# Attention and routed experts on one core: list bases summed by TensorE, blocks without GpSimd's drain, first and last octets reordered

## The chip, the cores and the metric

The kernel runs on one core of a Trainium2 chip. The core has five engines with their own instruction streams: TensorE (PE; its weight loads are PEld), VectorE (DVE), ScalarE (ACT), GpSimd (POOL) and SyncE (SP), which wait for one another by semaphores. The metric is device time in microseconds (us) of one execution.

## The reference

The input x is 128 graphs of 128 nodes with 128 features. First comes graph attention: each row is normalised over its features, Wh = norm(x) @ W, a score s1[i] + s2[j] goes through a leaky ReLU, is masked by the adjacency, softmaxed over j, and the result is added to x:

```
e = s1[:, :, None] + s2[:, None, :]
e = where(adj == 0, -inf, where(e >= 0, e, 0.2 * e))
x1 = x + softmax(e) @ Wh
```

Then a mixture of 8 experts: the logits are norm(x1) @ Wr + br, the two best experts of each token get weights p / (p1 + p2), each chosen expert applies its scale and shift to norm(x1), a layer 128 to 512 with an exact gelu and a layer 512 to 128, and x1 plus the weighted sum of the two is the output.

## The kernel before, in words

The kernel has two blocks, each with one stream per engine; all engines meet at a block's end.

**First block (lines 979 to 1074).** The graphs are worked in 16 octets of 8 (NO is 16, j is an octet). An iteration i runs parts of several octets: the front of octet i+1 (normalise, transpose, scores, Wh), the softmax of octet i, the attention product and the residual of octet i-1, the router's logits and choice of octet i-2, and the ranks and places of octet i-3. The order on each engine is written out by hand: pe_iteration, act_iteration and dve_iteration call the parts in turn, i from -3 to 18. On VectorE some parts are generators that alternate() interleaves, one instruction of each in turn; the small instructions of a part depend on each other, and chain.follow() waits for the last one marked.

A token's row is written to a list of its expert. Its place in the list is a running base (base, one number for each of 8 experts and of first and second choices) plus its rank among the tokens of the octet. "hot" marks the choices; pe_ranks multiplies it by a triangular matrix and by ones and so counts in PSUM (rank_m) the tokens ahead of each, with a last column group for the octet's total. dve_place adds base to all ranks (place, L720), adds the totals to base (L725, which raises rank_read), picks the places by hot (chosen, L728; L733). The rows go out by 8 indirect DMAs of GpSimd for each octet (scatter_rows, L120). The choice forms gap, the difference of the two best logits, and "sign" from which expert has the lower number (L702); their product (L707) goes to ScalarE's two exponentials.

The experts' weights are split into a high and a low part in the same block: ScalarE forms high parts (act_highs2 for W2, act_highs1 for W1), VectorE low parts (dve_lows2, dve_lows1), and TensorE forms a bias of each expert by products of one column (pe_bias, 64 matmul records). HIGHS2 and LOWS2 say which experts in which iteration; W1's parts and the biases all stand at iteration NO or NO+1. When the last places are there, VectorE plans the tiles (dve_plan, which begins with tails, L754), SyncE fills the lists' ends with zeros (zero_tail, L115), loads the first weights and waits until the fills have landed.

**Second block (lines 1303 to 1403).** 76 tiles of 512 rows, 38 of first and 38 of second choices, pass through two layers in split precision: rows are loaded by SyncE, transposed by TensorE, multiplied (L1139, L1151), and scattered by GpSimd, at the end into the output (L1226). SyncE's first work there is a wait for all scatters of the first block and two loads of rows (L1248); GpSimd's last is a wait for all its scatters.

## Time and profile before

| what | value |
|---|---|
| time, median of 3 runs (range) | 831.06 us (828.99 to 832.2) |
| the profiled execution, its span | 830.32 us, 828.4 us |
| busy over the span: PE, DVE, ACT, POOL | 88%, 80%, 72%, 53% |
| mean granted TensorE clock | 0.94 |

The span runs from the first to the last instruction of the kernel; the execution's own time is 1.9 us longer. The shares are means over two blocks with different limits, so each stretch is read by itself. A granted clock of 1.00 is 2.4 GHz, of 0.50 is 1.2 GHz.

### The profile page before, as it was taken

To read this page: it belongs to the slowest core of one execution; us is meant where nothing else is said; L and a number is where in the kernel's file an instruction comes from. 1 tells how busy PE (TensorE), PEld (TensorE's weight loads), DVE (VectorE), ACT (ScalarE), POOL (GpSimd) and SP (SyncE) were. 2 spreads that over 40 slices of the span, in tenths; PEclk is the share of its full clock that TensorE was granted. 3 is DMA by queue.
4 is the path that set the end of the run, shared out by engine and by line. 5 is a ranking of instruction groups with operands and counts; after the bars stand their busy time and mean duration, and the time that the engine had idled before them with its cause. 6 is when DMAs were issued, how large, how long until landed. Compare 5 with 4: busy or idle time off the path is not lost.

```text
span 828.4 us, 19393 instructions
## 1 busy us (share of the span) xinstructions
PE 729.1 (88%) x4145; PEld 608.8 (73%) x4145; DVE 665.7 (80%) x2519; ACT 592.5 (72%) x1269; POOL 437.3 (53%) x462
## 2 busy tenths in 40 slices
PE   4889989998969039899999999999999999999990
PEld 3678877887869027777888788778888888888870
DVE  6799999999977827687888887778888788887870
ACT  4989898998962037677777777778777777777750
POOL 0004646555554702455566666566665666666663
PEclk9899999999975559999999999999999999999995
DMA  9602425222221766866757776796684646454410
GB/s 257 190 27 78 136 98 161 99 74 85 73 85 59 235 222 183 239 200 202 240 157 234 223 237 223 256 305 218 196 270 150 207 144 216 120 194 132 137 52 18
DMA packets 98783, 137.28 MB, mean 166 GB/s; under 512 B 11349, under 2 KB 79503, under 8 KB 98720
## 3 DMA queue, kind: packets, MB, share of 16 engines
q1 hardware_dynamic: 78848, 93.57, 37.0%
q0 software_dynamic: 18304, 42.39, 14.6%
q10 hardware_dynamic: 1568, 0.63, 0.3%
q8 instruction: 21, 0.34, 0.2%
q14 instruction: 42, 0.34, 0.2%
HBM read 53.19 MB, written 55.57 MB: 131 GB/s over the span
## 4 chain that ended last, share of the span: by engine, by line
PE 44%; DMA 5%; SPq 4%; issue 4%; DVE 2%; POOL 2%; ACT 1%; ACTq 0%; POOLq 0%; DVEq 0%
PE ps_l L1139 19%; PE ps_l L1151 19%; PE ps_x L1128 3%; DMA xs<-first_rows 3%; PE ps_y L1160 3%; DMA second_rows<-xs 2%; POOL out L1226 1%; SPq L1256 1%; SPq L1255 1%; SPq L1239 1%; DVE xs L1218 1%; SPq L108 1%; DMA xs<-second_rows 1%; DVE hs L1208 1%; DVE hs L1200 0%
## 5 line engine op out<-in xcount | busy, mean ns | idle before, releaser
L1139 PE MATMUL ps_l<-xT,w1c 128*128 128x512 f32 x912 | 244.5, 404 | 2.4 <-DVE xT L1193 1.5
L1151 PE MATMUL ps_l<-hs,w2c 128*128 128x512 f32 x912 | 229.3, 400 | 0.0
L1232 POOL DMA_INDIRECT second_rows<-xs x152 | 153.6, 1010 | 133.8 <-DVE xs L1218 97.0
L1208 DVE TENSOR_TENSOR hs<-hf,hs 128x512 fp32r<-128x512 f32 x304 | 211.4, 700 | 11.2 <-ACT hs L1180 3.0
L1173 ACT ACTIVATE hf<-ps_l,bias 128x512 f32<-128x512 f32 x304 | 196.0, 689 | 22.8 <-issue 8.0
L120 POOL DMA_INDIRECT first_rows<-stage x128 | 124.3, 971 | 159.0 <-DVE stage L733 123.0
L1226 POOL DMA_INDIRECT out<-xs x152 | 155.1, 1020 | 86.3 <-DVE xs L1218 48.9
L1139 PEld LDWEIGHTS ps_l<-xT,w1c 128*128 128x128 f32 x912 | 166.7, 190 | 36.9 <-issue 3.2
L1151 PEld LDWEIGHTS ps_l<-hs,w2c 128*128 128x128 f32 x912 | 165.8, 188 | 32.8
L1200 DVE CAST hs<-hf 128x512 fp32r<-128x512 f32 x152 | 76.0, 500 | 81.9 <-ACT hf L1173 79.9
L1186 ACT ACTIVATE yT<-ps_l,bias 128x512 f32<-128x512 f32 x76 | 52.4, 690 | 101.3 <-PE ps_l L1151 101.3
L1180 ACT CAST hs<-hf 128x512 fp32r<-128x512 f32 x152 | 94.5, 622 | 4.8
L1218 DVE SCALAR_TENSOR_TENSOR xs<-ps_y,xs 128x128 f32<-128x128 f32 x304 | 84.9, 340 | 0.0
L1128 PE MATMUL ps_x<-ident,xs 128*128 128x128 f32 x304 | 46.8, 277 | 34.8 <-DMA xs<-first_rows 34.3
L1128 PEld LDWEIGHTS ps_x<-ident,xs 128*128 128x128 f32 x304 | 37.9, 143 | 47.8 <-DMA xs<-first_rows 37.7
L1193 DVE TENSOR_TENSOR xT<-ps_x,xT 128x512 fp32r<-128x512 f32 x76 | 52.0, 684 | 15.6 <-ACT xT L1167 15.6
L452 ACT ACTIVATE xn<-tok,shift,root 128x128 f32<-128x128 f32 x128 | 52.4, 488 | 3.9 <-DVE shift L622 3.9
L424 ACT ACTIVATE ex<-ex,nbig 128x128 f32<-128x128 f32 x128 | 50.1, 404 | 0.0
L360 PEld LDWEIGHTS ps_u<-a1rep,xnT 128*128 128x128 f32 x256 | 36.4, 205 | 18.1 <-issue 18.1
L1167 ACT CAST xT<-ps_x 128x512 fp32r<-128x512 f32 x76 | 44.1, 581 | 7.4 <-PE ps_x L1128 7.4
L1160 PE MATMUL ps_y<-ident,yT 128*128 128x128 f32 x304 | 45.6, 272 | 1.8 <-ACT yT L1186 1.8
L1160 PEld LDWEIGHTS ps_y<-ident,yT 128*128 128x128 f32 x304 | 37.7, 140 | 12.7 <-ACT yT L1186 2.6
(151 smaller groups left out, 973.3 us busy)
## 6 DMA issues: line engine op xcount, KB each, us to landing
xs<-first_rows SPq DMA_DIRECT2D x38, 520.0 KB
xs<-second_rows SPq DMA_DIRECT2D x38, 516.0 KB
w1c<-w1s SPq DMA_DIRECT2D x31, 512.0 KB
w2c<-w2s SPq DMA_DIRECT2D x31, 512.0 KB
tok<-in_x SPq DMA_DIRECT2D x15, 512.0 KB, 3.9
first_rows<-zeros SPq DMA_DIRECT2D x8, 520.0 KB, 6.0
second_rows<-zeros SPq DMA_DIRECT2D x8, 516.0 KB, 4.8
second_rows<-xs POOLq DMA_INDIRECT x152
```

The costliest lines, as they stand in the source:

```text
L120: nc.gpsimd.indirect_dma_start(out=firsts_dram, out_offset=bass.IndirectOffsetOnAxis(ap=stage[r][:, b, SLOT1:SLOT1 + 1].bitcast(I32), axis=0),
L1128: last = nc.tensor.transpose(ps_x[:, c, :], xs[q][:, c, XH - 1:XH - 1 + D], ident[:])
L1139: last = nc.tensor.matmul(ps_l1[c][:], w1c[r][:, a, c * P:(c + 1) * P], xT[r][:, b, :], start=(n == 0), stop=(n == 2))
L1151: last = nc.tensor.matmul(ps_l2[:], w2c[r][:, a, c * D:(c + 1) * D], hs[r][:, b, c, :], start=(c == 0 and n == 0), stop=(c == HC - 1 and n ...
L1160: last = nc.tensor.transpose(ps_y[:, c, :], yT[:, c * P:(c + 1) * P], ident[:])
L1173: nc.scalar.activation(hf[c][:], ps_l1[c][:], ACT.Gelu, bias=biases[:, ds(column + c, 1)]).then_inc(gelu_ok, 1)
L1180: nc.scalar.copy(hs[q % 2][:, 0, c, :], hf[c][:]).then_inc(acthigh_ok, 1)
L1200: nc.vector.tensor_copy(hs[q % 2][:, 0, c, :], hf[c][:]).then_inc(high_ok, 1)
L1208: nc.vector.tensor_tensor(hs[q % 2][:, 1, c, :], hf[c][:], hs[q % 2][:, 0, c, :].bitcast(F32), ALU.subtract).then_inc(low_ok, 1)
L1218: last = nc.vector.scalar_tensor_tensor(held, ps_y[:, c, :], xs[q][:, c, weight:weight + 1], held, ALU.mult, ALU.add)
L1226: nc.gpsimd.indirect_dma_start(out=out_rows, out_offset=bass.IndirectOffsetOnAxis(ap=xs[q][:, c, ID - 1:ID].bitcast(I32), axis=0), in_=xs[ ...
L1232: nc.gpsimd.indirect_dma_start(out=seconds_dram, out_offset=bass.IndirectOffsetOnAxis(ap=xs[q][:, c, 0:1].bitcast(I32), axis=0), in_=xs[q] ...
```

## The change

- pe_ranks begins with one more product, of the identity with base (f32, repeated over the 9 column groups), so that rank_m holds places and new bases; it also waits for rank_read of the octet before. dve_place loses "place"; "chosen" reads rank_m, and base is copied from its last group.
- "sign" goes: gap times (lower - 0.5) is formed in one instruction, and the exponentials scale by 2 and -2.
- Both blocks are opened with no_gpsimd_drain=True.
- First octets: the normalisation of octet 1 on ScalarE moves from iteration 0 into iteration -1; W2's high parts move one iteration later, its low parts are formed two at a time in iterations 1 to 4 instead of four in each of 0 and 1.
- Last octets: in iteration NO the attention product of octet 15 is first on TensorE; biases and W1's high parts are split over iterations NO-1 and NO; W1's low parts over NO+1 (behind the places) and NO+2 (with the bias sum, ahead of the places).

```diff
@@ -212,10 +212,9 @@
             picks = sb("picks", [P, 2, OCT])
             ends2 = sb("ends2", [P, 2, OCT])
             lower = sb("lower", [P, OCT])
-            sign = sb("sign", [P, OCT])
+            halfgap = sb("halfgap", [P, OCT])
             hot = sb("hot", [P, OCT + 1, 2, E], BF16)
             base = sb("base", [P, 2, E])
-            place = sb("place", [P, OCT, 2 * E])
             chosen = sb("chosen", [P, OCT, 2 * E])
             gap = sb("gap", [P, OCT])
             egap = sb("egap", [P, OCT, 2])
@@ -265,7 +264,6 @@
             root_step = sem("root_step")
             choice_step = sem("choice_step")
             place_step = sem("place_step")
-            place_ok = sem("place_ok")
             id_ok = sem("id_ok")
             base_ok = sem("base_ok")
             plan_step = sem("plan_step")
@@ -392,7 +390,13 @@
 
 
                 pe.wait_ge(both_ok, j + 1)
-                nc.tensor.matmul(rank_m, tri[:], hot[:], start=True, stop=False)
+                if j >= 1:
+                    pe.wait_ge(rank_read, j)
+                else:
+                    pe.wait_ge(base_ok, 1)
+                nc.tensor.matmul(rank_m, ident[:], base[:].rearrange("p l e -> p (l e)").unsqueeze(1).to_broadcast(
+                    [P, OCT + 1, 2 * E]), start=True, stop=False)
+                nc.tensor.matmul(rank_m, tri[:], hot[:], start=False, stop=False)
                 for s in range(1, OCT + 1):
                     last = nc.tensor.matmul(rank_m[:, s * 2 * E:], ones[:], hot[:, 0:OCT + 1 - s], start=False,
                                             stop=(s == OCT))
@@ -440,8 +444,8 @@
 
             def act_gap(act, j):
                 act.wait_ge(gap_ok, j + 1)
-                for l, sign_of in enumerate((1.0, -1.0)):
-                    last = nc.scalar.activation(egap[:, :, l], gap[:], ACT.Exp, scale=sign_of)
+                for l, sign_of in enumerate((2.0, -2.0)):
+                    last = nc.scalar.activation(egap[:, :, l], halfgap[:], ACT.Exp, scale=sign_of)
                 last.then_inc(egap_ok, 1)
 
             def act_norm1(act, j, r, h):
@@ -699,12 +703,9 @@
                                         ranked[:].unsqueeze(1).unsqueeze(1).to_broadcast([P, OCT, 2, E]),
                                         ALU.is_equal).then_inc(both_ok, 1)
                 yield True
-                chain.mark(nc.vector.tensor_scalar(sign[:], lower[:], 2.0, -1.0, ALU.mult, ALU.add))
-                yield True
-                chain.follow()
                 if j >= 1:
                     dve.wait_ge(egap_ok, j)
-                nc.vector.tensor_tensor(gap[:], gap[:], sign[:], ALU.mult).then_inc(gap_ok, 1)
+                nc.vector.scalar_tensor_tensor(halfgap[:], lower[:], -0.5, gap[:], ALU.add, ALU.mult).then_inc(gap_ok, 1)
                 yield True
 
             def dve_place(dve, j):
@@ -717,16 +718,12 @@
                 chain.mark(nc.vector.reciprocal(stage[r][:, :, SLOT2 + 1:WB + 1:WB - SLOT2 - 1], share[:]))
                 yield True
                 dve.wait_ge(rank_ps, j + 1)
-                nc.vector.tensor_tensor(place[:], rank_m[:, 0:2 * OCT * E].rearrange("p (b l) -> p b l", l=2 * E),
-                                        base[:].rearrange("p l e -> p (l e)").unsqueeze(1).to_broadcast([P, OCT, 2 * E]),
-                                        ALU.add).then_inc(place_ok, 1)
-                yield True
-                dve.wait_ge(place_ok, j + 1)
-                nc.vector.tensor_tensor(base[:].rearrange("p l e -> p (l e)"), base[:].rearrange("p l e -> p (l e)"),
-                                        rank_m[:, 2 * OCT * E:], ALU.add).then_inc(rank_read, 1)
-                yield True
-                chain.mark(nc.vector.tensor_tensor(chosen[:], hot[:, 0:OCT].rearrange("p b l e -> p b (l e)"), place[:],
+                chain.mark(nc.vector.tensor_tensor(chosen[:], hot[:, 0:OCT].rearrange("p b l e -> p b (l e)"),
+                                                   rank_m[:, 0:2 * OCT * E].rearrange("p (b l) -> p b l", l=2 * E),
                                                    ALU.mult))
+                yield True
+                nc.vector.tensor_copy(base[:].rearrange("p l e -> p (l e)"),
+                                      rank_m[:, 2 * OCT * E:]).then_inc(rank_read, 1)
                 yield True
                 chain.follow()
                 with nc.allow_low_precision(reason="one term of each sum is not zero, a whole number below 2^24"):
@@ -862,8 +859,8 @@
                                         ALU.add).then_inc(bias_ok, 1)
                 dve.wait_ge(bias_ok, 2)
 
-            def dve_lows1(dve):
-                for e in range(E):
+            def dve_lows1(dve, experts):
+                for e in experts:
                     dve.wait_ge(high1, e + 1)
                     dve.wait_ge(b1_ps, e + 1)
                     nc.vector.scalar_tensor_tensor(w1s[:, e, 1, :], raw1[:, e, :], cols[:, LG + e:LG + e + 1],
@@ -877,18 +874,23 @@
                                             ALU.subtract).then_inc(low2, 1)
                     yield True
 
-            HIGHS2 = {-1: range(0, E // 2), 0: range(E // 2, E)}
-            LOWS2 = {0: range(0, E // 2), 1: range(E // 2, E)}
+            HIGHS2 = {0: range(0, E // 2), 1: range(E // 2, E)}
+            LOWS2 = {1: range(0, 2), 2: range(2, 4), 3: range(4, 6), 4: range(6, E)}
+            BIASES = {NO - 1: range(0, E // 2), NO: range(E // 2, E)}
+            HIGHS1 = {NO - 1: range(0, 6), NO: range(6, E)}
+            LOWS1 = {NO + 1: range(0, 6), NO + 2: range(6, E)}
 
             def has(j):
                 return 0 <= j < NO
 
             def pe_iteration(pe, i, r):
+                if i == NO:
+                    pe_attend(pe, i - 1, 1 - r)
                 if has(i - 3):
                     pe_ranks(pe, i - 3)
                 if has(i - 2):
                     pe_xhT(pe, i - 2)
-                if has(i - 1):
+                if has(i - 1) and i < NO:
                     pe_attend(pe, i - 1, 1 - r)
                 if has(i + 1):
                     pe_xnT(pe, i + 1, 0)
@@ -903,19 +905,19 @@
                     pe_front(pe, i + 1, 1)
                 if i == -2:
                     pe_columns(pe)
-                if i == NO:
-                    for e in range(E):
-                        pe_bias(pe, e)
+                for e in BIASES.get(i, ()):
+                    pe_bias(pe, e)
 
             def act_iteration(act, i, r):
                 if has(i - 3):
                     act_gap(act, i - 3)
-                if has(i + 1):
+                if has(i + 1) and i != 0:
                     act_norm1(act, i + 1, 1 - r, 0)
                 if has(i - 2):
                     act_xhT(act, i - 2)
+                if has(i + 1) and i != 0:
+                    act_norm1(act, i + 1, 1 - r, 1)
                 if has(i + 1):
-                    act_norm1(act, i + 1, 1 - r, 1)
                     act_xnT(act, i + 1, 0)
                 if has(i):
                     act_exp(act, i, 0)
@@ -923,9 +925,8 @@
                     act_xnT(act, i + 1, 1)
                 if has(i):
                     act_exp(act, i, 1)
-                if i == NO:
-                    for e in range(E):
-                        act_highs1(act, e)
+                if i == -1:
+                    act_norm1(act, 1, r, 0)
                 for e in HIGHS2.get(i, ()):
                     act_highs2(act, e)
                 if has(i + 1):
@@ -933,8 +934,12 @@
                     act_wh(act, i + 1, 1 - r, 0)
                 if has(i):
                     act_prT(act, i)
+                for e in HIGHS1.get(i, ()):
+                    act_highs1(act, e)
                 if has(i - 1):
                     act_norm2(act, i - 1, r)
+                if i == -1:
+                    act_norm1(act, 1, r, 1)
                 if has(i + 1):
                     act_relu(act, i + 1, 1)
                     act_wh(act, i + 1, 1 - r, 1)
@@ -946,15 +951,17 @@
                     dve_scores(dve, i)
                 elif has(i - 1):
                     dve_last_sums(dve, i - 1)
-                if i == NO + 1:
-                    dve_lows1(dve)
-                    dve_bias(dve)
                 streams = []
                 if has(i - 1):
                     streams.append(dve_residual(dve, i - 1, r))
                 if has(i - 3):
                     streams.append(dve_place(dve, i - 3))
+                if i == NO + 2:
+                    dve_lows1(dve, LOWS1[i])
+                    dve_bias(dve)
                 alternate(*streams)
+                if i == NO + 1:
+                    dve_lows1(dve, LOWS1[i])
                 streams = []
                 if has(i + 3) and i >= 0:
                     streams.append(dve_moments1(dve, i + 3, 1 - r))
@@ -976,7 +983,7 @@
                 for i in range(-3, NO + 3):
                     iteration(i, i % 2)
 
-            with nc.Block() as block:
+            with nc.Block(no_gpsimd_drain=True) as block:
                 @block.sync
                 def _(sp):
                     sp.dma_start(adjs[:], adj).then_inc(small_in, 16)
@@ -1300,7 +1307,7 @@
             def present(t, low, high=NT):
                 return not isinstance(t, int) or low <= t < high
 
-            with nc.Block() as block:
+            with nc.Block(no_gpsimd_drain=True) as block:
                 @block.gpsimd
                 def _(pool):
                     def step_of(t, q, turn, second):
```

## Rows read from the trace of the kernel before

**Rows 1.** Stretches: us, busy us of PE PEld DVE ACT POOL, clock, DMA share

```profile
818.90:828.38 9.48, 0.00 (x0) 0.00 (x0) 0.00 (x0) 0.00 (x0) 0.00 (x0) 0.50 0.00 0
102.00:116.00 14.00, 12.90 (x105) 11.25 (x104) 13.78 (x94) 12.79 (x40) 7.79 (x10) 1.00 0.35 116
...
252.00:263.00 11.00, 11.00 (x54) 11.00 (x53) 10.61 (x50) 1.84 (x6) 7.21 (x8) 0.50 0.28 99
280.00:296.50 16.50, 0.00 (x0) 0.00 (x0) 8.71 (x24) 0.64 (x1) 6.75 (x7) 0.50 1.02 346
```

**Rows 2.** Line of the second block: duration ns min/median/max, start us

```profile
L1303 POOLq DRAIN  x1: 9216/9216/9216, 818.9 to 818.9; - x1
```

**Rows 3.** Line of the first block, as before

```profile
L979 POOLq DRAIN  x1: 16479/16479/16479, 279.1 to 279.1; - x1
...
L979 SPq DRAIN  x1: 7/7/7, 294.0 to 294.0; - x1
```

**Rows 4.** Chain of waits, start of the second block: start us, us, what

```profile
297.01 3.69 DMA xs<-first_rows
```

**Rows 5.** DMA issues from 276 to 290: count, KB each, us to landing

```profile
first_rows<-zeros SPq DMA_DIRECT2D x7, 520.0 KB, 6.0
```

**Rows 6.** Timeline of VectorE, usual octets: start us, us, engine line op

```profile
103.21 0.29 DVE L698 TENSOR_TENSOR hot<-ends,ranked 128x128 bf16<-128x128 f32 x1
...
117.30 0.29 DVE L698 TENSOR_TENSOR hot<-ends,ranked 128x128 bf16<-128x128 f32 x1
...
174.79 0.17 DVE L702 TENSOR_SCALAR sign<-lower 128x8 f32<-128x8 f32 x1
174.99 0.17 DVE L707 TENSOR_TENSOR gap<-gap,sign 128x8 f32<-128x8 f32 x1
...
179.28 0.28 DVE L720 TENSOR_TENSOR place<-ps_m,base 128x128 f32<-128x128 f32 x1
179.48 0.34 DVE L540 SCALAR_TENSOR_TENSOR stage<-ps_h,rden,tok 128x128 f32<-128x128 f32 x1
...
180.08 0.28 DVE L728 TENSOR_TENSOR chosen<-hot,place 128x128 f32<-128x128 bf16 x1
```

**Rows 7.** Timeline of TensorE, usual octet; in brackets idle before and releaser

```profile
173.90 1.06 PE L366 MATMUL ps_wh<-gw,xnT 128*128 128x128 f32 x8
...
176.24 1.09 PE L323 MATMUL ps_t<-ident,stage 128*128 128x128 f32 x8 [0.80 <-DVE stage L644]
```

**Rows 8.** Timeline of ScalarE, first octets

```profile
21.72 3.19 ACT L452 ACTIVATE xn<-tok,shift,root 128x128 f32<-128x128 f32 x8
...
28.84 2.17 ACT L837 CAST w2s<-w2s 128x512 fp32r<-128x512 f32 x4
```

**Rows 9.** Timeline of VectorE, first octets

```profile
16.08 0.17 DVE L622 SCALAR_TENSOR_TENSOR shift<-mean,root 128x8 f32<-128x8 f32 x1
...
39.51 0.69 DVE L876 TENSOR_TENSOR w2s<-w2s 128x512 fp32r<-128x512 f32 x1
40.12 0.29 DVE L557 BATCH_NORM_STATS2 bn<-tok 128x6 f32<-128x128 f32 x1
...
49.71 2.16 DVE L540 SCALAR_TENSOR_TENSOR stage<-ps_h,rden,tok 128x128 f32<-128x128 f32 x8
...
92.89 0.35 DVE L540 SCALAR_TENSOR_TENSOR stage<-ps_h,rden,tok 128x128 f32<-128x128 f32 x1
```

**Rows 10.** Waits of VectorE from 40 to 90: us in total, times, longest

```profile
DVE stage L540 <- PE ps_h L387: 1.8, 2, 1.1
```

**Rows 11.** Timeline of TensorE, last octets

```profile
241.75 0.30 PE L395 MATMUL ps_m<-hot,tri 128*128 128x144 bf16 x1 [4.49 <-DVE hot L698]
...
250.79 12.78 PE L825 MATMUL ps_wh<-cols,w1s 128*128 128x1 f32 x64
```

**Rows 12.** Timeline of VectorE, last octets

```profile
247.31 0.35 DVE L540 SCALAR_TENSOR_TENSOR stage<-ps_h,rden,tok 128x128 f32<-128x128 f32 x1 [3.77 <-PE ps_h L387]
...
269.43 0.23 DVE L657 TENSOR_TENSOR lg<-ps_m,ratio 128x64 f32<-128x64 f32 x1 [3.43 <-PE ps_m L346]
```

More of the change, by code:

```diff
@@ L719, in dve_place @@
                 dve.wait_ge(rank_ps, j + 1)
[L720 to L722 removed]
+                chain.mark(nc.vector.tensor_tensor(chosen[:], hot[:, 0:OCT].rearrange("p b l e -> p b (l e)"),
+                                                   rank_m[:, 0:2 * OCT * E].rearrange("p (b l) -> p b l", l=2 * E),
+                                                   ALU.mult))
                 yield True
[L724 to L729 removed]
+                nc.vector.tensor_copy(base[:].rearrange("p l e -> p (l e)"),
+                                      rank_m[:, 2 * OCT * E:]).then_inc(rank_read, 1)
                 yield True
```

1 line of the change is left out of this document (removed).

## The prediction

> **What bounds the kernel now.** I read the windows by stage first [rows 1], then the two block ends, then the engines inside the first block. The profiled execution took 830.32 us, its span 828.4. The first block runs to 295.8 us, the second to 818.9, and then come 9.48 us in which no engine and no DMA is busy. The row of the last block's line says what fills them: GpSimd's drain, which starts at 818.9 and takes 9.216 us [rows 2]. At the end of the first block GpSimd's drain ends at 295.6 and SyncE's, the next latest, at 294.0 [rows 3].
>
> Inside the first block a usual octet is set by VectorE: of 14.00 us it is busy 13.78, TensorE 12.90, ScalarE 12.79, at the full clock of 2.4 GHz [rows 1]; and "hot" stands 14.09 us behind "hot" of the octet before, 103.21 to 117.30 [rows 6]. Where octets begin and end this isn't so. Until the first octets are through, ScalarE and TensorE hold VectorE up; in the last two VectorE waits 3.77 us for the attention product of octet 15 and 3.43 us for its logits [rows 12]. The second block is TensorE's stage, and the change touches nothing in it but its end.
>
> **Last drain.** What remains at 818.9 is GpSimd's drain alone, 9.2 us. Every scatter into the output has been waited for before it starts, so without it the block's last barrier can pass at once: -9.2. What the drain does, and whether something after the span (1.9 us of the execution lie around it) would have to wait for the same work, isn't to be seen here; so the bounds are 0 and 9.2. I take 9.2, as no queue moves a byte in these microseconds [rows 1].
> The Trainium skill speaks against this: "Runtime: NRT & Kernel Launch", The ~15µs preamble/postamble breakdown, puts a barrier that waits for all engines and a reset of the DMA rings behind each kernel. By it work still pending in GpSimd would only move behind the span and the sum would be 9.2 us higher; no row of this trace shows that stretch.
>
> **Middle drain.** The barrier then waits for SyncE at 294.0, at most 1.6 us earlier. What starts there is the load of the first tile, 3.69 us in free queues [rows 4]; from 280 to 296.5 the DMA engines are all busy [rows 1], and the zero fills of that stretch need 6.0 us to land [rows 5]. A load moved into the last 1.1 us of that crowd wins 1.6 at best and loses 0.7 (6.0 - 3.69 - 1.6) at worst. I take -1.0, nearer to the free load, as most of its life lies past 296.5.
>
> **VectorE in a usual octet.** Two instructions go: the sign (174.79 to the next at 174.99, 0.20 us) and the sum of places (179.28 to 179.48, 0.20) [rows 6]. The fused half gap costs what the product did; the copy of the bases costs what their sum did; the product "chosen" now reads PSUM. The row of "place" that reads PSUM lasts 0.28 us, that of "chosen" from SBUF also 0.28 [rows 6], so I add nothing for it. So 0.40 us go, 14.09 becomes 13.69.
> The Trainium skill ("VectorE: DVE Perf Modes", The TRN2 errata) charges 62 cycles more for a PSUM source; by that the sum would be some 1 us higher over 16 octets, an estimate from that page; the two rows don't bear it out.
>
> **TensorE in a usual octet.** It gains one f32 product of the identity with 144 columns, two passes. One pass of 128 columns costs 1.06/8 = 0.13 us [rows 7], so 0.27; the bounds are 0.2 and, at half clock, 0.6. It stands behind the wait for "hot" and ahead of the ranks, and the transposes queue behind it. There TensorE waits 0.80 us for VectorE's normalised rows [rows 7]; 0.20 of that goes with the sign and 0.27 with the product, 0.3 is left. Its other wait, for the bases, has ended before: VectorE writes the bases of one octet ahead of the next one's "hot". Over an octet TensorE's slack shrinks from 14.09 - 12.90 = 1.2 to 0.5 us. If that cover is gone, as after a half-clock window, each 0.27 is paid in full.
> From the sixth iteration to the thirteenth there are 8 octets: -3.2. In the two that follow (no statistics of new octets) TensorE is itself the last: +0.5. One half-clock window, such as stretches an octet here and there, costs VectorE 0.6 us more than before, as the slack is smaller. Sum -2.1, bounds 0 and -6.4 (16 x 0.40).
>
> **First octets.** ScalarE has no gap from 21.72, where it normalises octet 1 (3.19 us), to the end of the casts at 28.84 + 2.17 [rows 8]. Now it does this work while octet 0 is under way: the first half can start when VectorE has the root, 16.08 + 0.17 [rows 9], the second half follows before 20.4, and octet 0 is delayed by at most 0.4, which its waits for TensorE take up. So octet 1's transposes are copied at 21.75 instead of 24.8, and the casts, still in this place, end 3.0 us earlier; the second half of its scores no longer waits for TensorE, another 1.0: -4.0. In the next iteration VectorE has two low halves of W2 to form instead of four, each 0.61 us (39.51 to 40.12) [rows 9]; ScalarE has four casts more (2.1 us) and makes VectorE wait 0.8: the residual of octet 1, at 49.71, comes 4.4 earlier.
> The price is behind it: six low halves, formerly in VectorE's idle time or that iteration, now stand in the three iterations from 49.71 to 92.89 [rows 9], 3.7 us. Against that go 1.8 us of waits for TensorE in these iterations [rows 10], which earlier octets leave TensorE time to avoid, and 0.4 x 2.5 = 1.0 for the two instructions gone. Net +0.9: at 92.89 the lead is 3.5. Bounds 0 (TensorE's waits stay, and the early start is lost in the iteration with the casts) and 5.
>
> **Last octets.** The attention product of octet 15, for which VectorE waits 3.77 us [rows 12], no longer queues behind the ranks and transposes that VectorE itself releases; but 32 of the 64 bias products now stand ahead of it, 12.78/2 = 6.4 us at the 1.2 GHz that they ran at. TensorE has 4.49 us idle there [rows 11], so the product starts about 243, 2 us earlier, while the ranks of octet 13, now behind it, come out at 247.7, just ahead of 248.2, some 0.9 behind that wait's end, when VectorE asked for them: -0.5, and the logits of octet 14 give that back. An iteration later 6.4 us of bias products stand ahead of octet 15's logits, not 12.8, and VectorE forms six low halves of W1 in that wait (6 x 0.68 = 4.1): the logits are there at 265.4 instead of 269.43 [rows 12], -4.0. Then two low halves and the bias sum (1.7 us) stand ahead of the last places, where VectorE waited 0.4 and lost two instructions: +0.7. Sum -3.3; bounds 0 (TensorE at half clock is late with the ranks) and -4.8. All that follows, the zero fills and weights up to 294.0, is a chain that starts with the last places, and moves with it.
>
> **Sum.** 830.3 - 9.2 - 1.0 - 2.1 - 3.5 - 3.3 = 811.2. The median of the runs stands 0.7 above the profiled execution; I say 811.5.
>
> **Rivals.**
> 1. *The last drain's work is only moved.* Whatever takes 9.2 us goes on behind the span, and the execution waits for it: 811.5 + 9.2 = 820.7. For it: the drain outlasts all landings. Against: no DMA moves then. The rule of the Trainium skill named above is this rival's. 14%; with a flag that leaves the drains as they are (821.7), 2% more.
> 2. *The low halves eat the head start.* VectorE sets the pace in the three iterations and TensorE's waits stay: 3.5 lost, 815.0. For it: VectorE is busy 13.78 of 14. 12%.
> 3. *TensorE's order costs the tail what the split gives*: ranks and logits late at 1.2 GHz, 814.8. For it: the bias products run at that clock, 0.50 granted, though TensorE is busy throughout [rows 1]. 9%.
> 4. Rivals 1 to 3 together: 827.5, within 0.5% of the time before (4.2 us, about what a measurement can tell from no change). 3%.
> 5. *Slower: TensorE becomes the bound of the first block at half clock.* An octet's 12.90 + 0.27 us of TensorE become 26.3, 12.6 more than 13.7. Two octets in that state undo the whole gain (811.5 + 25 = 836.5); it decides from the point at which more than 19.5/12.6 = 1.5 octets run so. For it: the stretch at 252, with loads of weights for few columns, ran so. Against: the usual octet runs at 1.00. 4%.
>
> **How the numbers follow.** My forecast has 56%, with a range of its own from 806 to 816 (the bounds of head, octets and tail seldom meet). It and rivals 2 and 3 lie below 816, rival 1 ends at 820.7; 805 to 821 leaves out rivals 4 and 5, the unchanged flag and the edges, under 2 in 10. Faster by over 0.5%: 0.93; within: 0.03; slower: 0.04.
>
> **What would show it.** No GpSimd drain of microseconds at the block ends, and the span ending within 0.5 us of the last scatter's landing; "hot" to "hot" 13.7 us in usual octets, with TensorE's wait for the normalised rows at 0.3; the residual of octet 1 near 45; the last "lg" of VectorE some 9 us ahead of 269.43; SyncE the last at the first barrier. It is wrong if the time around the span grows by as much as the span loses, if waits for TensorE appear in most octets, or if the second block's 523 us change by more than 2.

## The result, and the profile after

The changed kernel takes 807.86 us (median of 4 runs, 805.93 to 808.17), the kernel before, beside it, 830.02 (4 runs, 827.87 to 832.2). The ratio is 0.9728, 95% interval 0.9696 to 0.976: 22 us, or 2.7%, less. The profiled execution took 807.98 us, its span 805.9. Forecast were 811.5, with 805 to 821.

The difference of the two profiled executions, 22.34 us, is read best by points that both kernels pass. Starts in us:

| point | before | after | gained since the point above |
|---|---|---|---|
| first residual of the sixth iteration | 92.89 | 89.44 | 3.45 |
| hot of octet 13 | 241.40 | 235.36 | 2.59 |
| the plan's first instruction (tails) | 275.16 | 261.97 | 7.15 |
| first load of rows of the second block | 297.01 | 282.15 | 1.67 |
| end of GpSimd's last scatter | 817.41 | 804.17 | -1.62 |
| end of the execution | 830.32 | 807.98 | 9.10 |

The windows of the changed kernel (the columns of [rows 1]):

```profile
114.00:128.00 14.00, 13.46 (x111) 11.94 (x110) 13.69 (x96) 13.16 (x41) 8.32 (x10) 1.00 0.35 118
225.00:232.80 7.80, 6.87 (x63) 6.71 (x61) 7.11 (x46) 6.27 (x25) 3.67 (x5) 1.00 0.20 70
232.80:239.60 6.80, 6.80 (x33) 6.80 (x33) 5.33 (x37) 4.80 (x11) 5.27 (x7) 0.50 0.28 100
239.60:246.40 6.80, 6.56 (x65) 6.30 (x63) 5.87 (x36) 2.30 (x4) 3.05 (x5) 1.00 0.18 62
246.40:262.00 15.60, 9.86 (x54) 9.09 (x54) 14.26 (x64) 3.33 (x10) 11.85 (x12) 0.50 0.26 95
804.20:805.80 1.60, 0.00 (x0) 0.00 (x0) 0.00 (x0) 0.00 (x0) 0.00 (x0) 0.50 0.01 0
```

The usual octet (first line; 14 us now hold a little more than one) has TensorE busy 13.46 of 14 us where it was 12.90; VectorE with 13.69 is still ahead. In the last octets the clock is 0.50, then 1.00, then 0.50 again: that will matter. Behind the last scatter's end, 804.17, 1.7 us of the span are left, where 11.0 were (817.41 to 828.4). Before, GpSimd's wait for that scatter was over 1.5 us behind the same point, where the drain began (818.9 [rows 2]); so the span now ends some 0.2 us behind such a wait.

VectorE's timeline, the lines that answer to [rows 6, 9, 12]:

```profile
45.82 2.16 DVE L544 SCALAR_TENSOR_TENSOR stage<-ps_h,rden,tok 128x128 f32<-128x128 f32 x8
...
89.44 0.35 DVE L544 SCALAR_TENSOR_TENSOR stage<-ps_h,rden,tok 128x128 f32<-128x128 f32 x1 [0.22 <-PE ps_h L385]
...
114.32 0.29 DVE L702 TENSOR_TENSOR hot<-ends,ranked 128x128 bf16<-128x128 f32 x1
127.94 0.29 DVE L702 TENSOR_TENSOR hot<-ends,ranked 128x128 bf16<-128x128 f32 x1
...
238.76 0.35 DVE L544 SCALAR_TENSOR_TENSOR stage<-ps_h,rden,tok 128x128 f32<-128x128 f32 x1 [1.30 <-PE ps_h L385]
...
240.64 0.29 DVE L721 TENSOR_TENSOR chosen<-hot,ps_m 128x128 f32<-128x128 bf16 x1 [0.86 <-PE ps_m L401]
...
255.68 0.22 DVE L661 TENSOR_TENSOR lg<-ps_m,ratio 128x64 f32<-128x64 f32 x1 [0.26 <-PE ps_m L344]
...
261.97 0.15 DVE L751 CAST tails<-base 1x16 int32<-1x16 f32 x1
```

Hot to hot is 13.62 us, where 14.09 stood. The two great waits of the last octets, 3.77 us for the attention product and 3.43 for the logits, are 1.30 and 0.26. The product "chosen", now from PSUM, lasts 0.29.

TensorE's timeline, against [rows 7, 11]:

```profile
114.88 0.41 PE L397 MATMUL ps_m<-base,ident 128*128 128x144 f32 x2
115.86 1.09 PE L321 MATMUL ps_t<-ident,stage 128*128 128x128 f32 x8 [0.24 <-DVE stage L648]
...
231.25 5.45 PE L822 MATMUL ps_wh<-cols,w1s 128*128 128x1 f32 x32
...
243.58 4.41 PE L822 MATMUL ps_wh<-cols,w1s 128*128 128x1 f32 x32
...
248.56 0.85 PE L397 MATMUL ps_m<-base,ident 128*128 128x144 f32 x2 [0.57 <-DVE hot L702]
```

The wait for the normalised rows fell from 0.80 to 0.24. The two groups of bias products took 5.45 and 4.41 us.

The first block's end, against [rows 3, 4]: SyncE's row of the block's line, then the chain of waits (start, us, what).

```profile
L986 SPq DRAIN  x1: 7/7/7, 280.0 to 280.0; - x1
```

```profile
274.49 6.14 DMA first_rows<-stage
...
282.15 3.66 DMA xs<-first_rows
```

SyncE now ends the block, as forecast; what the first load then waits for is the landing of the last scatter, at 280.63.

### The profile page after: what moved, and what is told of

Read it like the earlier page. It is cut to its first block, busy times and chain, and to the rows that moved or that the text cites. A ratio compares the mean times of both kernels' runs of the same rounds, so it can differ in the third digit from the quotient of the medians.

```text
span 805.9 us, 19442 instructions
## 1 busy us (share of the span) xinstructions
PE 727.3 (90%) x4177; PEld 608.2 (75%) x4177; DVE 660.5 (82%) x2487; ACT 590.7 (73%) x1269; POOL 439.8 (55%) x462
## 3 DMA queue, kind: packets, MB, share of 16 engines
q0 software_dynamic: 18304, 42.39, 14.9%
## 4 chain that ended last, share of the span: by engine, by line
PE 55%; DVE 17%; issue 8%; DMA 6%; POOL 5%; SPq 4%; ACT 4%; ACTq 0%; DVEq 0%; POOLq 0%
PE ps_l L1146 20%; PE ps_l L1158 19%; PE ps_x L1135 3%; PE ps_y L1167 3%; POOL first_rows L120 3%; DVE stage L544 2%; DVE bn L553 2%; DMA xs<-first_rows 2%; DVE bn L561 2%; PE ps_h L385 2%; POOL out L1233 2%; PE ps_t L321 1%; DMA xs<-second_rows 1%; SPq L1263 1%; DMA second_rows<-xs 1%
## 5 line engine op out<-in xcount | busy, mean ns | idle before, releaser
L120 POOL DMA_INDIRECT first_rows<-stage x128 | 126.6, 989 | 143.5 <-DVE stage L730 108.4
L1146 PEld LDWEIGHTS ps_l<-xT,w1c 128*128 128x128 f32 x912 | 168.4, 192 | 36.1 <-issue 2.1
L1207 DVE CAST hs<-hf 128x512 fp32r<-128x512 f32 x152 | 77.9, 512 | 80.3 <-ACT hf L1180 79.2
L358 PEld LDWEIGHTS ps_u<-a1rep,xnT 128*128 128x128 f32 x256 | 34.6, 196 | 16.4 <-issue 16.4
```

The costliest lines, as they stand in the source:

```text
L120: nc.gpsimd.indirect_dma_start(out=firsts_dram, out_offset=bass.IndirectOffsetOnAxis(ap=stage[r][:, b, SLOT1:SLOT1 + 1].bitcast(I32), axis=0),
L1146: last = nc.tensor.matmul(ps_l1[c][:], w1c[r][:, a, c * P:(c + 1) * P], xT[r][:, b, :], start=(n == 0), stop=(n == 2))
L1207: nc.vector.tensor_copy(hs[q % 2][:, 0, c, :], hf[c][:]).then_inc(high_ok, 1)
```

## The experiments

Each kernel is the changed kernel with one edit, unless said otherwise. Times are medians with their range, and the ratio to the kernel before, run beside it, with its 95% interval; the last columns are distances in the profiles, in us: A from the hot of octet 4 to that of octet 13, B from there to the plan's first instruction, C from there to the first load of rows, D from there to the end of the last scatter.

| kernel | time | ratio | A | B | C | D |
|---|---|---|---|---|---|---|
| before (profile of the result) | 830.02 | 1 | 124.10 | 33.76 | 21.85 | 520.40 |
| changed | 807.86 (805.93 to 808.17) | 0.9728 (0.9696 to 0.976) | 121.04 | 26.61 | 20.18 | 522.02 |
| both drains back | 818.73 (818.18 to 821.05) | 0.987 (0.985 to 0.989) | 121.04 | 30.56 | 21.45 | 520.28 |
| middle drain back | 810.04 (802.98 to 812.44) | 0.9749 (0.969 to 0.9809) | 121.04 | 30.47 | 21.64 | 518.47 |
| first octets back | 812.44 (808.11 to 813.23) | 0.9775 (0.9743 to 0.9808) | 121.05 | 28.47 | 20.86 | 523.07 |
| last octets back | 812.94 (810.21 to 814.64) | 0.98 (0.9782 to 0.9819) | 121.03 | 32.76 | 20.16 | 520.10 |
| VectorE's two back | 812.47 (811.51 to 813.72) | 0.9807 (0.9769 to 0.9846) | 124.07 | 27.92 | 21.16 | 520.59 |
| before, with flags alone | 818.31 (817.6 to 820.99) | 0.9887 (0.9847 to 0.9928) | 124.64 | 32.06 | 21.50 | 519.20 |
| W2's parts early | 807.18 (805.36 to 811.29) | 0.9756 (0.9708 to 0.9805) | 121.10 | 26.63 | 20.17 | 521.32 |
| bases' product first | 809.61 (803.77 to 811.16) | 0.9759 (0.9701 to 0.9816) | 121.07 | 26.61 | 20.22 | 522.44 |
| fills late | 808.98 (806.78 to 812.26) | 0.9744 (0.9692 to 0.9797) | 121.07 | 30.55 | 17.55 | 524.39 |
| TensorE busy, in groups | 808.88 (805.03 to 809.51) | 0.9751 (0.9704 to 0.9799) | 121.04 | 26.60 | 21.43 | 517.86 |
| 16 records of bias | 806.4 (one run) | | 121.01 | 24.96 | 20.23 | 523.07 |
| TensorE busy, unbroken | 809.38 (806.31 to 810.74) | 0.9748 (0.972 to 0.9777) | 121.08 | 30.77 | 21.01 | 517.79 |

**Both drains back**

```diff
-            with nc.Block(no_gpsimd_drain=True) as block:
+            with nc.Block() as block:
...
-            with nc.Block(no_gpsimd_drain=True) as block:
+            with nc.Block() as block:
```

> The changed kernel with GpSimd's drain back at the end of both blocks, and nothing else. Theory: both drains stood on the path. At the end the 9.2 us of [rows 2] come back; at the first block's end GpSimd's drain ends some 7 us behind its last table (275.45 in the changed kernel), near 282.4 against the barrier's 280.2, so +2. Together some +11, 819 us; the span grows by as much and the time around it stays near 2 us. Rival (rival 1 of the prediction): what the drains do is only moved behind the span; then the span grows by 9 us, the time around it shrinks, and the time stays at 808 to 810.

818.73 us: 10.9 more than the changed kernel. The rows of the two blocks' lines, first GpSimd's and SyncE's of the first block, then GpSimd's of the second (duration ns min/median/max, start us):

```profile
L986 POOLq DRAIN  x1: 15996/15996/15996, 268.4 to 268.4; - x1
L986 SPq DRAIN  x1: 7/7/7, 282.7 to 282.7; - x1
```

```profile
L1310 POOLq DRAIN  x1: 9216/9216/9216, 807.7 to 807.7; - x1
```

At the end the same 9.216 us are back, and the span ends at 817.1; the execution is 1.8 us longer than its span, against 2.1 without the drain and 1.9 before. So the work was not put off to a place behind the span, and rival 1 falls. Of the 10.9 us between the profiles of the two kernels 8.9 stand behind the last scatter and 1.3 in C. The other 0.7 is what is left of larger differences of both signs (B 3.95 longer, D 1.74 shorter), so the good fit of the sum is in part chance.

**Middle drain back**: the first of these two lines alone.

> The changed kernel with GpSimd's drain back at the end of the first block alone. Theory: the drain ends some 7 us behind GpSimd's last table, as in the kernel before (288.7 to 295.6), so the barrier moves from 280.2 to about 282.4 and the first load of rows with it: +1.7 to +2.2, of which the transfers in the queues may take up to 0.9. Rival: the load of the rows waits for the last scatter (landed at 280.63) and for busy queues in any case: 0 to +0.7. The prediction's own term was 1.0.

GpSimd's and SyncE's rows of the first block's line:

```profile
L986 POOLq DRAIN  x1: 16523/16523/16523, 267.8 to 267.8; - x1
L986 SPq DRAIN  x1: 7/7/7, 282.7 to 282.7; - x1
```

The drain lasted from 267.8 for 16.5 us, to 284.3, SyncE's came at 282.7: 1.6 us, just under the 1.7 to 2.2 expected. Net, C is 21.45 to 21.85 in the three profiles with this drain and 20.2 to 21.5 (mean 20.6) in the eight without it whose fills and TensorE's end are as changed: about 1.1, though only 0.35 between the kernel before and its copy with the flags. The time alone couldn't have told it (802.98 to 812.44).

**First octets back**

```diff
-            HIGHS2 = {0: range(0, E // 2), 1: range(E // 2, E)}
-            LOWS2 = {1: range(0, 2), 2: range(2, 4), 3: range(4, 6), 4: range(6, E)}
+            HIGHS2 = {-1: range(0, E // 2), 0: range(E // 2, E)}
+            LOWS2 = {0: range(0, E // 2), 1: range(E // 2, E)}
...
-                if has(i + 1) and i != 0:
+                if has(i + 1):
                     act_norm1(act, i + 1, 1 - r, 0)
```

(and the second half's call likewise; the two calls for i == -1 go).

> The changed kernel with the first octets in the order of the kernel before (the normalisation of octet 1 in iteration 0, W2's high parts from iteration -1, low parts four in each of iterations 0 and 1). Theory: the prediction's term, +3.5 us: VectorE's residual of octet 1 stands at 50 instead of 45.8, that of the sixth iteration near 92.9 instead of 89.4, and the lead stays to the end: 811.3. Rival 2: the low halves would have stood in idle time, and the sixth iteration's residual comes within 0.5 of 89.4: 808.

Here is VectorE's residual of the sixth iteration, first in this kernel, then in one with the changed first octets (middle drain back):

```profile
91.03 0.35 DVE L544 SCALAR_TENSOR_TENSOR stage<-ps_h,rden,tok 128x128 f32<-128x128 f32 x1 [0.22 <-PE ps_h L385]
```

```profile
88.68 0.35 DVE L544 SCALAR_TENSOR_TENSOR stage<-ps_h,rden,tok 128x128 f32<-128x128 f32 x1 [0.23 <-PE ps_h L385]
```

2.35 us, kept to the hot of octet 13 (235.69 against 233.35). This is the widest pair: in the nine profiles with the changed first octets and without VectorE's two instructions, the same residual stands at 88.68 to 90.01, at 89.44 in the changed kernel's own, without any half clock ahead of 64. So the order is worth 1.0 to 2.35 us there. In four of the nine, the changed kernel among them, a half-clock stretch from about 93 to 97 then takes most of it: an octet of 14.9 us in place of 13.6, and the hot of octet 13 at 235.33 to 235.96. My expectation of 3.5 was put wrongly: the prediction's 3.5 held 1.0 for VectorE's two instructions, which this kernel keeps; the share of the order was 2.5. Rival 2, by which nothing is left at this residual, falls. One thing stays unseparated: the three profiles with the old first octets (this one, before, flags alone) show half clock between 23 and 32, the eleven others none before 64.

**Last octets back**

```diff
-            BIASES = {NO - 1: range(0, E // 2), NO: range(E // 2, E)}
-            HIGHS1 = {NO - 1: range(0, 6), NO: range(6, E)}
-            LOWS1 = {NO + 1: range(0, 6), NO + 2: range(6, E)}
+            BIASES = {NO: range(0, E)}
+            HIGHS1 = {NO: range(0, E)}
+            LOWS1 = {NO + 1: range(0, E)}
...
-                if i == NO:
-                    pe_attend(pe, i - 1, 1 - r)
```

(and the attention product again behind the ranks, the low parts and the bias sum ahead of the places).

> The changed kernel with the last octets in the order of the kernel before (the attention product of octet 15 behind the ranks, all 64 bias products and W1's high parts in iteration NO, all low parts ahead of the places). Theory: of the 13.2 us that the first block's last places came earlier, 5.9 were there at the residual two iterations before, so the order of the last octets is worth 7.3, not the 3.3 of the prediction: 815.2, with the last logits near 263 instead of 255.7. If the term was 3.3 as worked out: 811.2 and the last logits near 259. If half of it was the granted clock of the bias products, which no order here commands, the bias products take 12 us at 0.50 again and the time lies at the upper figure; if they run at the full clock in part, between the two.

5.1 us more by the medians: 812.94 lies between the two expectations, 811.2 and 815.2, and so do the last logits, 260.24, between 259 and 263 (the bias products took 11.36 us). B is 32.76. That is 6.15 more than in the changed kernel's profile, but 2.2 more than in that with both drains back, whose code is the same up to here. The two lines of VectorE's timeline that bound B, of this kernel and then of that with both drains back, and last TensorE's timeline of that one, with its bias products:

```profile
233.35 0.28 DVE L702 TENSOR_TENSOR hot<-ends,ranked 128x128 bf16<-128x128 f32 x1
...
266.11 0.15 DVE L751 CAST tails<-base 1x16 int32<-1x16 f32 x1
```

```profile
233.86 0.28 DVE L702 TENSOR_TENSOR hot<-ends,ranked 128x128 bf16<-128x128 f32 x1
...
264.42 0.15 DVE L751 CAST tails<-base 1x16 int32<-1x16 f32 x1
```

```profile
231.07 6.83 PE L822 MATMUL ps_wh<-cols,w1s 128*128 128x1 f32 x32
...
245.35 6.96 PE L822 MATMUL ps_wh<-cols,w1s 128*128 128x1 f32 x32
```

What differs with it is the granted clock. The first stretch of half clock in the last octets (it begins between 227 and 239 us) lasted 6.8 us in four profiles of the changed order (B 26.6 each), 10.2 in two (27.92, 28.47) and 13.6 in four (30.47 to 30.77): some 2 us of B for each 3.4 us. The old order had 10.2 in all three of its profiles, and B was 32.06 to 33.76. At the same 10.2 us the order alone is worth 32.76 - 28.47 = 4.3 (the kernel with the first octets back differs from the changed one ahead of B only). That figure is known to some 1.7 us only: the kernel before and its copy with the flags, one code up to here, have 33.76 and 32.06 at the same 10.2.

**VectorE's two instructions back, TensorE's product out**

```diff
-                nc.vector.scalar_tensor_tensor(halfgap[:], lower[:], -0.5, gap[:], ALU.add, ALU.mult).then_inc(gap_ok, 1)
+                chain.mark(nc.vector.tensor_scalar(halfgap[:], lower[:], 2.0, -1.0, ALU.mult, ALU.add))
...
+                nc.vector.tensor_tensor(gap[:], gap[:], halfgap[:], ALU.mult).then_inc(gap_ok, 1)
...
-                nc.tensor.matmul(rank_m, ident[:], base[:].rearrange("p l e -> p (l e)").unsqueeze(1).to_broadcast(
-                    [P, OCT + 1, 2 * E]), start=True, stop=False)
```

> The changed kernel with VectorE's two instructions back (sign; places formed by adding the bases on VectorE) and without TensorE's product of the bases; drains and orders as changed. Theory: a usual octet is VectorE's and costs 0.40 us for the two instructions, the last two before the tail are TensorE's and cost nothing. From the hot of octet 4 to that of octet 13, 121.04 us in the changed kernel (nine octets), it becomes 121.04 + 7 x 0.40 = 123.8, and the time about 811. Rival: the product that TensorE gained gives most of it back, as TensorE was ready to become the bound; then the nine octets stay within 0.6 us of 121.04.

The hots of octets 4 and 13:

```profile
114.91 0.29 DVE L698 TENSOR_TENSOR hot<-ends,ranked 128x128 bf16<-128x128 f32 x1
...
238.98 0.28 DVE L698 TENSOR_TENSOR hot<-ends,ranked 128x128 bf16<-128x128 f32 x1
```

124.07 us, 3.0 more, where 123.8 was expected; in the eleven kernels with the fused form A lies between 121.01 and 121.10, whatever else was edited. In the first seven of the nine octets it is 0.48 each (this kernel has one half-clock stretch in them, 136 to 140; away from it three octets take 14.09 again, as before the change); in the last two, TensorE's own, this kernel is 0.06 and 0.27 the faster, which I read as the price of the base product where TensorE is last. The run doesn't part the two instructions from each other. In the whole, 4.6 us.

**The kernel before with the flags alone**

```diff
-            with nc.Block() as block:
+            with nc.Block(no_gpsimd_drain=True) as block:
...
-            with nc.Block() as block:
+            with nc.Block(no_gpsimd_drain=True) as block:
```

> The kernel before with no_gpsimd_drain=True on both blocks and nothing else. Theory: 9.2 us at the end and 1.3 to 1.7 between the last places and the first load of rows: 830.0 - 10.7 = 819.3. Rival 1 of the prediction: 828 to 830. If the two gains and those of the orders and of VectorE add up without touching one another, this is the half of the whole gain of 22 that no instruction of an octet has a share in.

818.31 beside 828.89 of before: 10.6 us, of them 9.0 behind the last scatter (817.6 - 813.73 = 3.87 us in the profile, against 12.91) and little in the middle (C 21.50 against 21.85), for here the chain shows another wait in the drain's place, the last scatter, landing 1.2 us behind the barrier (291.9). That the sum meets the expected 10.7 is luck: the middle gave 0.35 for 1.3 to 1.7, and stretches in which nothing was changed made up the rest. The chain's line of that scatter:

```profile
285.62 7.48 DMA first_rows<-stage
```

**W2's parts early** (only HIGHS2 and LOWS2 as before)

> The changed kernel with W2's high parts from iteration -1 and low parts four in each of iterations 0 and 1, as in the kernel before; the normalisation of octet 1 stays moved. It splits the head's term. The changed order is 2.35 us ahead of the old one at the hot of octet 2 (85.05 against 87.39, in runs without a half-clock stretch between). Theory: the lead comes from the moved normalisation, and where the low halves stand gives only back what it took: the hot of octet 2 between 84.5 and 85.6. Rival: without moving the halves the lead is lost in the iteration with four of them: 86.5 to 87.4.

The hot of octet 2 came at 85.58, with a half-clock stretch (64 to 68) in it, just inside the theory's bounds; the time is that of the changed kernel. The lead comes from the moved normalisation. Where the low halves stand costs something at first (the residual of octet 1 at 47.54, against 45.05 to 46.40 in the nine profiles above), but by the hot of octet 2 nothing of it can be measured.

**Bases' product first**

```diff
-                pe.wait_ge(both_ok, j + 1)
+                pe.wait_ge(lg_read, j + 1)
...
+                pe.wait_ge(both_ok, j + 1)
                 nc.tensor.matmul(rank_m, tri[:], hot[:], start=False, stop=False)
```

> The changed kernel with TensorE's product of the bases ahead of its wait for hot (and behind a wait that the logits of the octet have been read), so that it lies in TensorE's idle time. Theory: in a usual octet TensorE waits 0.2 to 0.35 us for the normalised rows anyway, so nothing moves there but what half-clock stretches charge: the nine octets between the hots of 4 and 13 stay within 0.3 us of 121.04, the last octets win at most 1 us; 807 to 808. Rival: since the change TensorE is the bound in usual octets, and the product (0.27) is paid in each: the nine octets fall by up to 9 x 0.27 = 2.4 us, to 118.6.

A 121.07, B 26.61: every hot, and the plan, within 0.05 us of the changed kernel's. The last octets won nothing, and the median, 809.61, lies above the expected 807 to 808, with runs from 803.77 to 811.16. TensorE isn't the bound of a usual octet, though VectorE now meets it (its waits of the changed kernel between 60 and 240, us in total, times, longest):

```profile
DVE stage L544 <- PE ps_h L385: 5.2, 10, 1.4
```

Mostly 0.2 us in an octet: the two are nearly balanced, and a next cut in VectorE alone would win little.

**Fills late**

```diff
-                    for n in range(NL):
-                        zero_tail(sp, 0, n)
+                    for n in range(2):
+                        zero_tail(sp, 0, n, filled1[n])
...
+                            if isinstance(t, int) and t + 2 < NL:
+                                sp.wait_ge(filled1[t + 2], 16)
                             sp_x(sp, t + 2, *ahead, is_second(t + 2, second))
+                            if isinstance(t, int) and t + 3 < NL:
+                                zero_tail(sp, 0, t + 3, filled1[t + 3])
```

> The changed kernel with five of the seven zero fills of the first list's ends (520 KB each, L115) moved into the second block, where each is waited for only two tiles ahead of the first that can read its expert; it relies on every expert having a first-choice token, as here. It asks what ends the stretch from the last places to the first load of rows now that GpSimd's drain is gone, 20.2 us in the changed kernel. Theory: the fills' crowd does, through SyncE's wait for their landing (280.0) and through the last scatter, which takes 6.14 us to land in it; with the crowd gone VectorE's plan (ending 14.3 us behind the last places, 276.3) and the scatters' landing some 3 us behind 275.45 are last, and the stretch falls to 17.5 to 18.5: 805.5. Rival: the chain is GpSimd's 16 table steps and the weights, which don't move, or the second block pays the fills back: 807 to 809.

Both halves came true at once: C fell to 17.55, and D rose to 524.39. The chain says why: the loads of rows now stand behind fills in the second block.

```profile
288.09 5.68 DMA first_rows<-zeros
...
295.65 4.25 DMA first_rows<-zeros
```

**TensorE busy, in groups**

```diff
                     iterations(lambda i, r: pe_iteration(pe, i, r))
+                    for n in range(64):
+                        if n == 40:
+                            pe.wait_ge(table_ok, 4)
+                        nc.tensor.transpose(ps_t[0][:, 0, :], ident[:], ident[:])
...
+                    for n in range(20):
+                        nc.tensor.transpose(ps_l2[:, 0:P], ident[:], ident[:])
                     pe_x(pe, 0, 0, 0)
```

> The changed kernel with TensorE given empty work where it has none: 64 transposes of the identity (40 behind the last ranks, 24 more when the plan's table is there) and 20 ahead of the second block's first tile, each 0.13 us at the full clock and 0.26 at half by the rows of real ones. It asks what the half clock from 246 to 294 costs and whether TensorE's 20 us without work hold it there. Theory: with work on TensorE the granted clock is 1.00 before the first tile's rows are there, and the tiles from 286 to 294, where TensorE is busy 6.5 of 8 us, win 2 to 4 us: 804 to 806. Rival: the clock stays at 0.50 through the empty work as it did through the bias products; then nothing moves, or the empty work costs up to 1 us.

The windows between the last ranks and the first tiles:

```profile
260.80:263.80 3.00, 3.00 (x20) 3.00 (x18) 2.72 (x12) 0.00 (x0) 2.39 (x3) 0.54 0.28 96
263.80:266.70 2.90, 2.90 (x27) 2.66 (x25) 2.44 (x13) 0.00 (x0) 2.30 (x4) 1.00 0.90 295
266.70:270.00 3.30, 0.00 (x1) 0.00 (x0) 3.09 (x8) 0.00 (x0) 2.69 (x3) 1.00 1.02 334
270.00:272.20 2.20, 0.00 (x0) 0.00 (x0) 2.01 (x11) 0.00 (x0) 1.59 (x3) 0.59 1.00 328
...
289.40:294.00 4.60, 3.50 (x17) 2.63 (x17) 2.53 (x5) 3.44 (x6) 0.00 (x0) 1.00 0.49 174
```

The clock rose at 264 under the empty work and fell at 270 behind TensorE's pause. The tiles from 289 ran at 1.00, and D fell by 4.2 to 517.86; C took 1.25 more, and the whole 808.88 isn't shown to be shorter.

**TensorE busy, unbroken**: range(115) without the wait, and range(32).

> The changed kernel with TensorE's empty work made unbroken: 115 transposes of the identity behind the last ranks and 32 ahead of the second block's first tile. With 40, 24 and 20 the granted clock rose at 264, fell again behind the 5.5 us in which TensorE had nothing to do, and came back at 288; the second block took 4 us less from its first load of rows to its last scatter (517.9 against 520.6 to 522.4 in five profiles with the same later half-clock stretch), while the wait for the zero fills took 1.9 us more, and no run of the whole was shorter for certain. Theory: the second block's gain is the clock's and stays (517 to 518), the longer wait for the fills was chance, and the time comes to 803 to 805, ahead of the changed kernel. Rival: the fall of the clock is put off to a later stretch, or the fills land later whenever TensorE runs beside them; then the time is 807 to 809.5 again.

```profile
267.00:276.00 9.00, 9.00 (x84) 9.00 (x83) 8.05 (x29) 0.00 (x0) 6.81 (x7) 1.00 1.02 331
...
280.50:284.20 3.70, 0.00 (x0) 0.00 (x0) 0.00 (x0) 0.01 (x1) 0.00 (x0) 0.50 1.04 387
284.20:290.70 6.50, 6.46 (x32) 6.49 (x33) 0.00 (x0) 1.48 (x2) 0.00 (x0) 0.53 0.77 228
```

D was again 517.79, so that half of the theory holds in the profiles, but behind the pause at the barrier the clock was 0.50 again, the empty work ran on to 290.7, 5.0 us behind the issue of the rows' load (285.69), where the load takes 3.7 elsewhere, and the time was 809.38. Why the times show nothing of D's 4 us stays open; in this profile C took up 0.8 and B, with 13.6 us of half clock, 4.2.

**16 records of bias** (for c in range(1) instead of range(HC); three columns of each bias left out)

> The changed kernel with 8 of the 64 bias products (one for each expert instead of four for each, the other three columns of each bias are left out; 64 records of two passes become 16). It asks whether the last octets' time hangs on these products or on the granted clock. In six profiles of the changed order the stretch from the hot of octet 13 to the plan's first instruction took 26.6 us with 6.8 us of half clock between 225 and 246, 27.9 and 28.5 with 10.2, 30.5 with 13.7. Theory: the products stand on the path twice (5.45 and 4.41 us in the changed kernel), and without three quarters of them the stretch falls to 22 to 24 at whatever clock; the half clock is there all the same, since in the old order it came ahead of the products. Rival: they lie beside VectorE's own work and the stretch stays above 25.5.

B 24.96, 1.65 less at the same 6.8 us of half clock, between the two expectations, though the groups shrank from 5.45 and 4.41 us to these:

```profile
231.00 1.71 PE L822 MATMUL ps_wh<-cols,w1s 128*128 128x1 f32 x8
...
240.50 1.03 PE L822 MATMUL ps_wh<-cols,w1s 128*128 128x1 f32 x8
```

So 7.1 us less of products win 1.65: most of them lie beside VectorE's work. The half clock, 229 to 237 here, is not theirs alone: it begins ahead of the first group, at 231.00.

## Why the prediction was right, and where it missed

**Last drain** (-9.2): 9.1 measured, and it comes and goes with the flag in two kernels. The page of the Trainium skill that spoke against it, "Runtime: NRT & Kernel Launch", The ~15µs preamble/postamble breakdown, isn't borne out as a price here: the time around the span went from 1.9 to 2.1 us.

**Middle drain** (-1.0): 1.67 between the two profiles, about 1.1 over eleven. The new wait is the last scatter's landing, 280.63, 0.4 behind the barrier; the forecast had named SyncE alone.

**VectorE's two instructions** (-0.40 an octet, 13.69): 13.62 hot to hot, 0.48 an octet by the kernel that puts them back (both at once), and 0.3 lost in the two TensorE-bound octets, where 0.5 was forecast; in all 2.59 up to the hot of octet 13, where 2.1 was forecast. The waits for TensorE, named as a sign against, did appear in most octets, but at 0.2 us: the slack went to the end of its cover and no further. The 62 cycles more for a PSUM source ("VectorE: DVE Perf Modes", The TRN2 errata, in the Trainium skill) don't show: "chosen" took 0.28 us from SBUF [rows 6] and 0.29 or 0.23 from PSUM.

**First octets** (-3.5 at the sixth iteration): 3.45 between the two profiles, and that it fits so well is luck. The kernel before with the flags alone, one code with the kernel before up to here, has this residual 1.5 us earlier than 92.89 (with 6.8 us of half clock ahead of it, against 13.6):

```profile
91.37 0.35 DVE L540 SCALAR_TENSOR_TENSOR stage<-ps_h,rden,tok 128x128 f32<-128x128 f32 x1
```

With the 88.68 to 90.01 of the changed first octets that makes 1.4 to 4.2. The residual of octet 1 came at 45.82 where 45.3 was worked out. Of the order's share, 2.5, 1.0 to 2.35 was measured. So the mechanism is shown (the earlier normalisation gives a lead, the low halves don't eat it), its size only roughly.

**Last octets** (-3.3): 7.15; this is the term that was mis-sized. The step was to reckon the bias products at half clock, 6.4 us for 32, and to let the last attention product gain 0.5 and the last logits 4.0. The ranks of octet 13, forecast to be just in time, made VectorE wait 0.86 us (at 240.64). The lead grew by 2.7 at the residual of octet 15 (247.31 to 238.76 is 8.55, of which 5.85 stood an iteration earlier) and by 5.2 more at the last logits (269.43 to 255.68 is 13.75). In the four profiles in which both groups ran at 0.50 but for some tenths at the start of the second (6.83 and 6.96 us in the one shown) B is 30.47 to 30.77, 3.0 to 3.3 below the 33.76 before: the forecast, at the clock that it assumed. The changed kernel's profile had 1.00 from 239.6 to 246.4 and up to 232.8. At an equal stretch of half clock the order gave 4.3, not 3.3; from there to 7.15 one 3.4 us of half clock less goes with 1.9 (28.47 to 26.61), and 1.0 lies between the kernel before and that with only the last octets back (33.76 and 32.76), within the 1.7 by which the two copies of the code before differ. The products themselves were the smaller part, as the run with 16 of them shows; that the clock works through all of TensorE's chain here is my reading, as no run holds the clock and changes nothing else. The bound I gave, 0 to -4.8, left the clock's gain out.

**The second block** (no change): 1.6 us more. Where the fills and TensorE's work are as in either kernel, D is 520.6 to 523.1 in the six profiles that have a half-clock stretch between 314 and 328, and 518.5 to 520.4 in the five that have none, that of before among them. What sets the stretch isn't known.

Sum of the misses: 3.85 in the last octets, 0.7 in the middle, 0.45 in the octets up to the thirteenth, against 1.6 in the second block and 0.1 at the end. They make the 3.2 us between the forecast's 811.2 and the profiled 807.98.

No version was shown to beat the changed kernel. W2's parts early, 807.18, is the same within its interval.

## What to carry to other kernels

Look at the end of each block for a drain that starts when everything has landed: here 9.2 us, the largest single gain, for a flag, in a kernel that has itself waited for all its scatters. Where a term hangs on the granted clock, reckon it at both levels: the same order stood 3 or 7 us ahead of the profile before, in profiles of the same code. And judge small edits by distances between points of the trace: nine octets repeat to 0.1 us in eleven kernels, while the times of one kernel spread over up to 9.5.

## What was unexpected of the hardware

Copies of the same code fall into few patterns of granted clock. The changed kernel and the one with the bases' product first had the same stretches of half clock in the first block and agree to 0.05 us up to the plan, while both kernels with a drain back, whose code is the same up to there, had 13.6 us of half clock instead of 6.8 and were 3.9 us longer in B. And empty work on TensorE brought the full clock in a place that is at half in every profile without it: it rose at 264, when TensorE had worked from 260.8 on, and fell at 270, when it had had nothing since 266.7.
